# Moving weight preparation and key turning later in the ramp of a fused decoder layer, with narrower filler matmuls

### What is the reference?

```python
qkv = x @ w_qkv.T                       # 16 heads, two maps each of depth 4
a1 = softmax(q1 @ k1.T * scale) @ v
a2 = softmax(q2 @ k2.T * scale) @ v
o  = a1 - lam * a2                      # lam from four small vectors
o  = rms_norm(o, sub_norm_w) * (1.0 - LAMBDA_INIT)
x  = layernorm(x + o @ w_proj.T + b_proj)
x  = layernorm(x + softmax(x @ ctx.T) @ ctx)
# then a product-key feed-forward:
xn = batch-normalized x
q  = xn @ w_q.T; sim = q . keys; top 8 of each half, top 8 of the sums
o  = gelu(x . key_in[idx]) * softmax(scores)
x  = layernorm(x + sum(o * key_out[idx]))
```

### What does the change do?

The scaling and turning of the projection weights goes from the end of step 0 to the end of step 2, and lambda's last steps and the key turning from the end of step 1 to the end of step 3, on all three engines. The four loads of key_in are issued two by two in steps 1 and 2, behind the transposes of those steps, and no longer ahead of step 0. The fillers are thinned: two matmuls of 512 columns a slot for three in step 0, one of 512 for 512 and 256 in steps 2 to 4, none in the last four slots of step 3, one in the first three slots of step 4 as in the rest, and five more at the end of step 2 are left out.

```diff
--- before.py
+++ after.py
@@ -349,10 +349,10 @@
             sp.dma_start(subw[:, :], sub_norm_w.unsqueeze(0).to_broadcast([128, E])).then_inc(sub_in, 16)
             sp.dma_start(bias_t[:, :], b_proj.unsqueeze(0).to_broadcast([T, D])).then_inc(sub_in, 16)
 
-            def key_loads(dst, src, s):
+            def key_loads(dst, src, s, parts=range(JJ)):
 
                 v = src.rearrange("(i jj j) d -> jj i (j d)", i=NK, jj=JJ)
-                for jj in range(JJ):
+                for jj in parts:
                     d = dst[NK * jj:NK * jj + NK]
                     if dst is kout:
                         sp.dma_start(d.rearrange("p j d -> p (j d)"), v[jj]).then_inc(s, 16)
@@ -360,10 +360,10 @@
                         sp.dma_start(d[:, 0:JP // 2, :, :].rearrange("p a b d -> p (a b d)"), v[jj]).then_inc(s, 16)
 
             sp.dma_start(keys_s[:, :, :, :], keys.rearrange("(r h) k p d -> (h k) r p d", r=2)).then_inc(keys_in, 16)
-            key_loads(gel[0], key_in, kin_in)
-
             def later_loads(i):
 
+                if i in (1, 2):
+                    key_loads(gel[0], key_in, kin_in, range(JJ // 2 * (i - 1), JJ // 2 * i))
                 if i == 9:
                     sp.dma_start(wq_s[:, :, :], w_q.rearrange("(g k) d -> k g d", k=KD)).then_inc(wq_in, 16)
                 if i == B + 4:
@@ -665,9 +665,9 @@
                         wait(act, s1["x2T_ps"], upto(i - 12))
                         wait(act, s1["pv2_ps"], b)
                         copy(p2T[:, :], p2T_ps).then_inc(s1["p2T_ok"], 1)
-                if i == 0:
+                if i == 2:
                     lambda_exp()
-                if i == 1:
+                if i == 3:
                     turned_proj()
                     turned_keys()
                 if i == B + 6:
@@ -1082,15 +1082,11 @@
             def spare(i, c):
 
                 if i == 0 and c >= 3:
-                    keep_busy(512, 512, 512)
+                    keep_busy(512, 512)
                 if i == 1 and c >= 3:
                     keep_busy(512)
-                if i == 2 and c >= 2 or i == 3 or i == 4 and c < 3:
-                    keep_busy(512, 256)
-                if i == 4 and c >= 3:
+                if i == 2 and c >= 2 or i == 3 and c < 4 or i == 4:
                     keep_busy(512)
-                if i == 2 and c == SLOTS - 1:
-                    keep_busy(512, 512, 512, 512, 512)
 
             pe.wait_ge(idle_set, 1)
             keep_busy(*[512] * 12)
```

### What did one profiled run look like?

The page is one execution under the profiler, slowest core; times in us unless marked ns, Lnnn a source line. Parts: engine busy times, 40 slices in busy tenths (PEclk is TensorE's granted clock), DMA queues, the critical chain, the costliest instruction groups (busy, mean ns, idle before and its releaser), DMA issues.

```text
span 406.1 us, 13724 instructions; the slowest of 8 cores (399.6 to 406.1 us)
## 1 busy us (share of the span) xinstructions
PE 339.2 (84%) x4943; PEld 220.7 (54%) x4943; DVE 334.0 (82%) x1123; ACT 284.4 (70%) x793; POOL 206.5 (51%) x593
## 2 busy tenths in 40 slices
PE   8599999999999999999999999999989730035664
PEld 3354565566666666666656666666677410035564
DVE  5168789999999999999999999997465589998593
ACT  3234899999999999999999999989832531014220
POOL 0111243666678758777676857877663210652200
PEclk9699999999999999999999999999986885555856
DMA  2965595497545433763555445820000200000000
GB/s 58 189 119 114 88 114 119 94 210 145 108 95 117 108 81 82 107 127 85 82 101 111 71 93 82 70 66 6 2 2 0 104 0 1 0 4 5 2 16 16
DMA packets 90042, 30.39 MB, mean 75 GB/s; under 512 B 75768, under 2 KB 89080, under 8 KB 89848
## 3 DMA queue, kind: packets, MB, share of 16 engines
q1 hardware_dynamic: 89832, 29.45, 39.0%
q10 hardware_dynamic: 144, 0.07, 0.1%
HBM read 11.94 MB, written 0.26 MB: 30 GB/s over the span
## 4 chain that ended last, share of the span: by engine, by line
PE 68%; issue 11%; DVE 10%; POOL 4%; ACT 3%; DMA 2%; SPq 1%; POOLq 0%; DVEq 0%; ACTq 0%
PE psum L1205 16%; PE psum L1155 15%; PE psum L1166 7%; PE psum L1236 6%; PE psum L1211 4%; PE psum L1269 3%; PE psum L1230 3%; PE psum L1080 3%; DMA bias_t<-in_L_attn_b_proj 2%; PE psum L1325 2%; PE psum L1251 2%; DVE top L916 1%; PE psum L1278 1%; DVE topi L925 1%; PE psum L1247 1%
## 5 line engine op out<-in xcount | busy, mean ns | idle before, releaser
L798 DVE TENSOR_REDUCE nmax<-psum 128x4 f32<-128x512 f32 x256 | 171.8, 676 | 15.0 <-PE psum L1205 13.6
L604 ACT ACTIVATE p<-psum 128x512 f32<-128x512 f32 x256 | 145.7, 603 | 1.9 <-PE psum L1211 0.8
L1211 PE MATMUL psum<-q,k 32*128 32x128 bf16 x1024 | 90.2, 216 | 0.0
L1205 PE MATMUL psum<-k,q 32*128 32x128 bf16 x1024 | 84.9, 215 | 3.6 <-ACT p L604 1.2
L1205 PEld LDWEIGHTS psum<-k,q 32*128 32x128 bf16 x1024 | 52.7, 92 | 51.8 <-issue 28.8
L1155 PE MATMUL psum<-p,vp 128*32 128x256 f32 x1024 | 68.5, 385 | 0.0
L1211 PEld LDWEIGHTS psum<-q,k 32*128 32x128 bf16 x1024 | 56.0, 92 | 3.0 <-ACT p L604 1.8
L477 POOL TENSOR_TENSOR qk_parts<-qk_rest,qk_parts 128x128 bf16<-128x128 f32 x32 | 14.6, 456 | 73.6 <-ACT qk_parts L552 73.6
L552 ACT ACTIVATE qk_parts<-psum 128x384 bf16<-128x384 f32 x64 | 28.0, 490 | 22.7 <-PE psum L1236 22.5
L552 ACT ACTIVATE pv_s<-psum 128x512 f32<-128x512 f32 x64 | 38.2, 597 | 5.0 <-PE psum L1155 4.0
L1166 PE MATMUL psum<-ident_p,pv_s 128*128 128x128 f32 x256 | 40.3, 280 | 0.1
(11 more groups left out here) (180 smaller groups left out, 740.7 us busy)
## 6 DMA issues: line engine op xcount, KB each, us to landing
xT_all<-in_xT SPq DMA_DIRECT2D x8, 256.0 KB, 3.3
x_all<-in_x SPq DMA_DIRECT2D x8, 256.0 KB, 3.3
cT_all<-in_ctxT SPq DMA_DIRECT2D x8, 240.0 KB, 3.0
c_all<-in_ctx SPq DMA_DIRECT2D x8, 240.0 KB, 3.4
iota_t<-const_iota SPq DMA_DIRECT2D x1, 1024.0 KB, 4.8
gel<-in_L_ffn_key_in SPq DMA_DIRECT2D x4, 128.0 KB, 9.1
k<-qk_parts SPq DMA_TRANSPOSE x32, 3.3
q<-qk_parts SPq DMA_TRANSPOSE x32, 3.3
```

Source lines behind the costliest of these rows:

```text
L604: nc.scalar.activation(p32[:, k, :], st_bank[k % 2][:, :], ACT.Exp, scale=SCALE).then_inc(s1["exp_ok"], 1)
L798: nc.vector.tensor_reduce(nmax[b % 2][:, MC * k:MC * k + MC], s_bank[k % 2][:, :].rearrange("q (g k) -> q g k", g=MC), AX.X, ALU.max, nega ...
L1205: last_s = mm(s_bank[at % 2][:, cols], q4[scored % DEEP][rows, slot, :], k4[scored % DEEP][rows, slot, :], start=True, stop=True)
L1211: last_st = mm(st_bank[k % 2][:, cols], k4[b % DEEP][rows, slot, :], q4[b % DEEP][rows, slot, :], start=True, stop=True)
```

### What were the times without the change?

| | before |
|---|---|
| time, median of 3 | 405.58 us (405.0 to 407.38) |
| the profiled execution, slowest core | span 406.1 us (cores 399.6 to 406.1) |
| PE busy | 339.2 us (84%) |
| DVE busy | 334.0 us (82%) |
| ACT busy | 284.4 us (70%) |
| POOL busy | 206.5 us (51%) |
| filler matmuls (L1080) | 22.5 us, 76 of them |
| maximum over scores (L798) | 256, 676 ns each |

### Did it help?

The kernel now needs 2.1% more time.

The changed kernel takes 414.96 us (414.55 to 415.09) against 406.09 us for the kernel before, a ratio of 1.0212 with a 95% interval of 1.0182 to 1.0242: slower by 2.1%, where 402.8 us was forecast. In some executions of a program on eight cores the cores of one die show a lower granted clock and the time is some per cent longer, so the ratios here leave executions with such a mark out, while the medians count all. The profiled execution took 414.83 us on the device; its slowest core, core 1, spans 413.0 us.

The account below looks back on a forecast made before the run. PE was taken to set the main loop's pace, with the change acting on the first five steps. Gain 5.0 - 2.2 - 2.6 + 2.0 = 2.2 us, up to 3.5, taken as 2.8: 402.8 us, range 400.8 to 405.3.

Parts of the forecast that it names:

- The head start: Ahead of the first scores: without the two waits they start near 16.4 us, 5.0 us earlier.
- The cost of turning later: Turning work moved into the ramp costs 0.3 us in step 2 and 2.3 in step 3, 2.6 in the sum.
- The failed step: PE idles some 4.5 us before the scores, so most of step 2 runs at the low clock: 2.2 us lost.
- The opposite case: Thin filling keeps 1.2 GHz through steps 2-4, key loads late: ramp loses over 5 us, about 408 us; chance slower 0.11.
- The second failed step: Thinner fillers over some 16 slots, with five wide fillers gone from step 2, give back about 2.0 us.
- The upper end of the sum: Total gain over the first five steps: up to 3.5 us if the slots shed the whole difference.

### Why was the prediction wrong?

The main cause of the slowdown is the granted clock of TensorE. In the changed kernel PE stands at 1.2 GHz for 20.5 to 41.0 us of the ramp, and in the kernel before for 0 to 6.8 us; on the slowest core four steps take 10.1 to 11.4 us each in place of 7.0 to 7.9. With all moves of the change kept and only the idle stretch and the slots filled as densely as before, the clock stays up and the kernel takes 403.72 us, not 414.96 (0.5% below the kernel before, and not 2.1% above it).

- **The head start was right.** It was forecast that the first scores would start near 16.4 us, 5.0 us earlier, once the first transposes don't queue behind the key loads and PE doesn't wait for the bias load. They start at 15.71 us instead of 21.37 on the slowest core.
- **The cost of turning later was set too high.** 2.6 us were forecast for the work put into steps 2 and 3, 2.3 of them for the key turning, read from rows in which the clock was low (0.85 + 1.45 us). With the moves kept, the fillers of before and the clock up, step 2 takes 0.1 us and step 3 1.5 us longer from projection to projection (8.0 and 8.45 us for 7.9 and 7.0), with 0.44 + 1.05 us of turning in the chain.
- **The failed step: the low clock was to cover only most of step 2, for 2.2 us.** The idle time and the fall were foreseen, but the way back was taken for granted, as the kernel before came back about 6 us after PE started again. It did so on projection, fillers and twelve transposes without a break. The changed kernel meets the low clock with score slots instead, which at 1.2 GHz take 1.07 us (0.54 of scores and 0.54 of filler in the chain), and stays low for 41.0 us on the slowest core. Steps 2 to 5 cost 13.6 us more on it, turning included, where the forecast had 2.8 (2.2 for the clock and 2.6 for the turning, less 2.0 for the fillers). The opposite case that the forecast named, the clock low through steps 2 to 4, was the right one; its 408 us was too little, since the low clock reached into step 5, and its second half, late key loads, did not occur (the turning at 32.6 us waited for none).
- **The second failed step: the thinner fillers were to give back 2.0 us.** They were priced as idle columns, 0.43 us a slot down to what DVE's maximum of 0.68 us allows. They were holding the clock. With the thin fillers alone and nothing moved the two executions that can be compared took 405.28 and 409.54 us (median of all four 410.05; the kernel before 403.78 to 406.93), a loss that the time alone leaves unsure; but seven of eight cores fell to 1.2 GHz between about 25 and 32 us although PE's waits from 18 to 31 us sum to 0.7 us at most. With the moves, the idle stretch filled and the slots left thin, all cores fell, and it took 412.45 us; with the old fillers and the idle stretch left open 411.4 us. Only both together gave 403.72. With the idle stretch filled and 768 columns a slot, but no fillers at the ends of steps 2 and 3, the fall came at 27.7 to 30.4 us, and it took 411.53 us. Which of the old fillers are needed beside those in the slots is open.
- **The upper end of the sum doesn't follow from its terms.** It was put at 3.5 us "if the slots shed the whole difference". 16 slots at 0.11 us (768 columns in 0.43 us, 512 in 0.32) and the 1.1 us of five fillers give back 2.9 us, and the sum would be 3.1. Nothing in the outcome hangs on it.
- **The slowest core was read as if it were all cores.** The first maximum on DVE started at 16.8 to 21.8 us across the cores of the kernel before, so the head start of 5.7 us exists on one core, and is 1.3 us on core 7 (first scores at 16.28 and 14.99 us). The long wait of PE, on the other hand, was 1.7 to 4.3 us before (for the prepared weights) and is 4.2 to 4.8 us on all eight cores after (for the transposed queries), so three cores on which the clock had never fallen now fall too. Even with the idle stretch and the slots filled the gain is 0.5%, the interval 0.3 to 0.8%. Spans then lie from 398.7 to 401.5 us, and those cores of the kernel before that never fell had 399.6 to 400.3: what is gained is mostly the spread between cores. Filling the idle stretch of the kernel before without any move wasn't tried.

The Trainium skill, page "TensorE: Matmul & The Clock Gate", section "HAM oscillation — how this bites in real kernels", has PE's waits for DMA between groups of matmuls take the clock down. The trace agrees for the 4.42 us that PE waited for the first transposes. The next section of that page of the Trainium skill, "A second HAM failure mode: psum-queue depth-cycling", describes a kernel in which small, frequent idle times between groups of matmuls do the same. The run with thin fillers alone is like it only in that no long wait precedes the fall: on core 6 the trace marks no wait from 18 us to the fall at 25.4, and PE's idle time from 22 to 24 us is 0.10 us in all, so neither such idle times nor the bank cycling named there is shown to be at work here.

### What carries over to other kernels?

Filler matmuls are part of the schedule, and a slot that is "faster" with fewer of them must be priced with the clock it will get: look at what PE does in the thinnest stretch of the ramp on every core, not at whether another engine would hide it. When work is moved away from a stretch in which the clock recovers, ask what dense work is left to bring it back, and what keeps it afterwards. And where the metric is the slowest of eight cores, read the granted clock of all of them: a mean hides that one core stays low twice as long.

### What was not expected of the hardware?

- The clock can fall without any long wait of PE. In the kernel before with thin fillers alone, PE of core 6 was busy 1.90 of the 2.00 us from 22 to 24 us by the profile's own account, and the clock fell in the next two. Busy time of PE, in which matmuls on 32 rows and on 128 count alike, is no measure of what keeps the clock.
- Once low, it stayed low in the changed kernel for 20.5 to 41.0 us of a stream in which PE was busy nearly throughout (8.00 of 8.00 us from 22 to 30), and identical programs on eight cores differed by 20.5 us in it, which was 8.9 us of span.
- 14 fillers in a row, put into the changed kernel behind the first scores of step 2, brought it back by 20.5 us on seven cores and at 22.6 us on the eighth, and all lost it again some 7 us later in thin slots: the kernel took 418.3 us, worse than without them.
- In two of the three kernels whose idle stretch was filled, cores 2 and 3 stood for some 3 to 5 us at a granted clock of 0.81, between the two levels: from 8.5 to 12 us with the fillers of before, and from about 16 to 21 us with 768 columns a slot. It cost little (with the fillers of before their spans, 401.2 and 399.3 us, lie among the others), and its cause was left open.
